# Two-layer attention kernel: a third score tile out of the values' bank, and a new order of each layer's last periods

## The chip, the cores and the metric

One Trainium2 chip, 8 cores. Each core computes 2 of the 16 images and exchanges nothing with the others. The metric is device microseconds of the slowest core, as the median of several runs. The engines are PE (TensorE), DVE (VectorE), ACT (ScalarE), POOL (GpSimd) and SP (SyncE, which issues the transfers).

## The reference

Two residual blocks on `x` of shape (16, 14, 14, 192), each a group normalisation followed by self-attention with 12 heads of 16 channels over 196 tokens:

```
x = x + L0(_gn(x));  x = x + L1(_gn(x))          # _gn: 32 groups of 6 channels, no gain or bias
L0: qkv = x @ qkv_w.T + qkv_b, q and v with a rank-4 addition;  attn = (q*scale) @ k.T
    attn += rel_h(q)[..., None] + rel_w(q)[..., None, :];  softmax;  out = attn @ v;  out @ proj_w.T + proj_b
L1: qkv = x @ w_qkv.T + b_qkv;  q, k, v = layer_norm(dwconv3x3(q|k|v, w_pool), g, b)
    attn as in L0 with 1/4 as scale;  o = attn @ v + q;  o @ w_proj.T + b_proj
```

## The kernel before, in words

Everything is written out by hand for five engines that run their own lists in order and meet at semaphores. Nothing reorders the work.

**Stages.** Per core, G = 2 images (index i): group statistics and projections of layer 0, `attention(0)`, the group normalisation of layer 1 (`group_norm_mean`, `group_norm_var`, `statistics`, `group_norm_spread`, `group_norm_apply`), the projections `tokens_qkv(t, i)` and convolutions `convolve(t)` for q, k, v (t = 0, 1, 2) with their layer norms, the relative positions `relative`, then `attention(1)` and the output.

**Attention.** A layer has 2 images of 12 heads, 24 heads in 6 parts of 4 heads (2 pairs). Scores are computed twice. First by head with queries on the partitions (`scores`; the first four heads by pairs in `scores_first`), for DVE to take the negated row maximum (`maxima`, into `neg_max`). For each part PE transposes these maxima (`transpose_max`), ACT writes them into four rows of `q_aug` (`save_max`), and PE computes the scores again, transposed and with the maximum subtracted (`scores_t`, a pair at a time). ACT takes the exponential (`softmax`, into one of 4 buffers of `probs`), PE multiplies by the values (`values`, a quad of 4 heads at a time, which also gives the sums), ACT copies the quad out (`take_attn`), DVE transposes and inverts the sums (`normalise`), POOL multiplies (the layer-1 tail's last quad: DVE), and PE projects (`project0`, `project_attn`). The order of PE is the list that `attention_steps` makes; DVE's and ACT's orders are their own functions `attention`.

**PSUM.** `bank_a` is two banks, used in turn for `scores` and for projections; `bank_b` is two tiles of two banks for `scores_first`, `scores_t`, and for the transposed maxima (always tile 0); `bank_c` is two banks, used in turn for `values`. A tile is written again only when its reader has counted its `a_done` or `b_done`.

**Keeping PE busy.** `keep_warm` issues matrix products on a tensor of zeros, whose result nobody reads; `WARM` says how many at each place.

**Layer 1's residual.** `project_residual(i, z)` puts the residual (q through the output matrix, and x) of token half z into PSUM: for image 1 ahead of `attention(1)` into `y_ahead`, for image 0 straight into the tile that the projection then adds to, in the middle of part 4 of the attention.

## Time and profile before

| | |
|---|---|
| runs | 129.88 us median of 3 (128.9 to 131.29) |
| the profiled execution | 129.74 us; span of its slowest core (core 7) 127.7 us |
| spans of the 8 cores | 124.3 to 127.7 us |
| PE busy | 112.0 us, 88% of the span |
| DVE, ACT, POOL busy | 74.8, 57.3, 23.0 us |
| chain that ended last | PE 58%, DVE 19%, issue 8%, ACT 8%, DMA 3%, POOL 2% |

The shares are means over stages with different limits, so the rows further down are read by stage. The 2.04 us between span and time lie outside what the change touches. In a row of a timeline, the first number is the start in us from the span's start, the second the stretch that the group of instructions takes up; a group's last matrix product is drawn some 0.25 us long, so the next row can begin before the group's end. The bracket gives the idle time ahead and what ended it. Products in fp32 are counted twice or more in "x".

### The profile page before, as it was taken

Reading aid. Unit: us, or ns where it says so; the run is one execution under the profiler, and the core shown is the slowest. Engines: PE = TensorE matmul, PEld = TensorE weight load, DVE = VectorE, ACT = ScalarE, POOL = GpSimd, SP = SyncE. Lnnn points to the kernel's source line nnn. Section 1 sums busy time; section 2 is a strip of 40 time slices with the busy share of each in tenths; the row PEclk is TensorE's granted clock in tenths of the full one; section 3 lists DMA queues with packets and bytes.
Section 4 is the critical chain, followed back from the end, with each engine's and each line's share of the span. In section 5 each row is a group of like instructions: output and inputs, shape, how many; then the busy total and the mean of one; then the engine's idle time right before and its main releaser. Section 6 shows DMA issues by size and latency. Waiting matters only on the chain.

```text
span 127.7 us, 2392 instructions; the slowest of 8 cores (124.3 to 127.7 us)
## 1 busy us (share of the span) xinstructions
PE 112.0 (88%) x920; PEld 85.7 (67%) x920; DVE 74.8 (59%) x192; ACT 57.3 (45%) x97; POOL 23.0 (18%) x34
## 2 busy tenths in 40 slices
PE   6998999927899998982999999999998789999960
PEld 2553559916677776842577979898695667798730
DVE  5957128506465996454722276799468668963251
ACT  0518574610367877610113051574304878754620
POOL 8970060000000111111000000510006601210110
PEclk9996899998569999999689999999999999999997
DMA  3881007457559860010000000074556000000011
GB/s 86 188 223 51 0 25 212 132 148 223 160 140 272 257 213 10 8 15 9 0 0 0 5 0 0 0 215 142 180 172 191 0 5 3 0 5 0 0 47 47
DMA packets 7050, 10.80 MB, mean 85 GB/s; under 512 B 847, under 2 KB 6209, under 8 KB 7040
## 3 DMA queue, kind: packets, MB, share of 16 engines
q1 hardware_dynamic: 7040, 10.66, 29.6%
q8 instruction: 7, 0.11, 0.3%
q14 instruction: 3, 0.02, 0.1%
HBM read 4.56 MB, written 0.30 MB: 38 GB/s over the span
## 4 chain that ended last, share of the span: by engine, by line
PE 58%; DVE 19%; issue 8%; ACT 8%; DMA 3%; POOL 2%; DVEq 0%
PE bank_b L457 7%; PE bank_a L502 5%; PE bank_b L686 4%; PE bank_b L535 4%; PE bank_a L561 4%; PE bank_a L665 4%; PE bank_c L553 4%; PE bank_b L526 4%; PE bank_b L490 4%; ACT probs L1079 3%; PE bank_a L584 3%; PE bank_a L457 3%; DMA q_aug<-rel 3%; DVE rel L821 3%; ACT q_aug L1057 3%
## 5 line engine op out<-in xcount | busy, mean ns | idle before, releaser
L842 DVE TENSOR_REDUCE neg_max<-bank_a 98x2 f32<-98x392 f32 x40 | 21.0, 558 | 7.5 <-PE bank_a L502 7.1
L1079 ACT ACTIVATE probs<-bank_b 98x784 f32<-98x784 f32 x24 | 19.1, 824 | 11.0 <-PE bank_b L535 10.8
L1215 POOL TENSOR_TENSOR attn<-attn,sums 128x196 f32<-128x196 f32 x11 | 6.6, 600 | 55.2 <-DVE sums L867 55.2
L502 PE MATMUL bank_a<-k_aug,q_aug 128*98 128x196 f32 x80 | 15.2, 290 | 0.7 <-ACT y_ahead L1198 0.4
L535 PE MATMUL bank_b<-q_aug,k_aug 128*98 128x196 f32 x96 | 14.1, 273 | 1.6 <-ACT q_aug L1057 1.6
L457 PE MATMUL bank_b<-idle 128*128 128x512 bf16 (+1 forms) x47 | 13.3, 414 | 1.5 <-DVE idle L967 1.2
L502 PEld LDWEIGHTS bank_a<-k_aug,q_aug 128*98 128x98 f32 x80 | 10.7, 180 | 4.9 <-DVE neg_max L842 2.6
L1057 ACT ACTIVATE q_aug<-bank_b 4x784 fp32r<-4x784 f32 x12 | 9.7, 809 | 8.9 <-PE bank_b L526 8.9
L535 PEld LDWEIGHTS bank_b<-q_aug,k_aug 128*98 128x98 f32 x96 | 11.4, 173 | 2.3 <-ACT q_aug L1057 2.2
L553 PE MATMUL bank_c<-probs,v_aug 128*32 128x196 f32 x192 | 11.3, 334 | 0.0
L490 PEld LDWEIGHTS bank_b<-full,rel_w 96*84 96x84 f32 x112 | 9.8, 162 | 0.7 <-DVE full L953 0.4
L490 PE MATMUL bank_b<-full,rel_w 96*84 96x56 f32 x112 | 10.1, 257 | 0.0
L860 DVE STREAM_TRANSPOSE sums_t<-attn 128x224 f32<-128x224 f32 x12 | 4.9, 406 | 8.1 <-issue 7.0
L457 PEld LDWEIGHTS bank_b<-idle 128*128 128x128 bf16 x47 | 4.7, 112 | 5.7 <-issue 2.5
L526 PE MATMUL bank_b<-head_consts,neg_max 98*4 98x98 f32 x48 | 6.6, 266 | 1.2 <-ACT probs L1079 0.9
L584 PE MATMUL bank_a<-attn,w_o 128*96 128x196 f32 x24 | 5.1, 342 | 2.9 <-POOL attn L1215 2.9
L553 PEld LDWEIGHTS bank_c<-probs,v_aug 128*32 128x32 f32 x192 | 6.2, 109 | 1.2 <-issue 0.5
L1044 ACT ACTIVATE rel<-bank_b 84x392 fp32r<-84x392 f32 x8 | 5.3, 668 | 3.0 <-PE bank_b L490 3.0
L1108 ACT ACTIVATE rstd<-bank_c,eps_gn 96x2 f32<-96x2 f32 (+1 forms) x3 | 0.8, 261 | 12.4 <-PE bank_c L478 12.4
L849 DVE TENSOR_REDUCE neg_max<-bank_b 98x4 f32<-98x784 f32 x4 | 3.7, 972 | 4.3 <-PE bank_b L511 4.3
L584 PEld LDWEIGHTS bank_a<-attn,w_o 128*96 128x96 f32 x24 | 3.5, 162 | 4.0 <-POOL attn L1215 3.4
L821 DVE TENSOR_TENSOR rel<-bank_b,rel 84x392 fp32r<-84x392 f32 x8 | 5.3, 694 | 1.4 <-ACT rel L1044 1.4
(114 smaller groups left out, 184.1 us busy)
## 6 DMA issues: line engine op xcount, KB each, us to landing
conv_w<-in_conv_taps SPq DMA_DIRECT2D x3, 771.8 KB
q_aug<-rel SPq DMA_DIRECT2D x16, 128.6 KB
q_aug<-high SPq DMA_DIRECT2D x8, 147.0 KB
k_aug<-high SPq DMA_DIRECT2D x8, 147.0 KB
q_aug<-low SPq DMA_DIRECT2D x4, 147.0 KB
k_aug<-low SPq DMA_DIRECT2D x4, 147.0 KB
w_o<-in_w_o SPq DMA_DIRECT2D x2, 288.0 KB
w_qkv<-in_w_qkv SPq DMA_DIRECT2D x1, 432.0 KB
```

Source lines behind the costliest of these rows:

```text
L457: mm(tile[:], idle[:, 0:128], idle[:, 0:tile.shape[-1]], start=True, stop=True)
L490: ins = mm(tile_b(use)[0:REL_ROWS, k, n * IC * W:(n + 1) * IC * W], rel_w[:, 2 * layer + axis, H - 1 - at:2 * H - 1 - at, :], src, start=T ...
L502: ins = mm(tile_a(use)[0:HALF, z * T:(z + 1) * T], q_aug[:, n // 2, i, n % 2, z * HALF:(z + 1) * HALF], k_aug[:, n // 2, i, n % 2, :], sta ...
L526: ins = mm(tile_b(use)[0:2 * FP, 0, z * HALF:(z + 1) * HALF], neg_max[:, i, f, z], ident[0:HALF, 0:HALF], start=True, stop=True)
L535: ins = mm(tile_b(use)[0:HALF, m, z * T:(z + 1) * T], k_aug[:, p, i, m, z * HALF:(z + 1) * HALF], q_aug[:, p, i, m, :], start=True, stop=True)
L553: ins = mm(tile_c(quad)[32 * j:32 * j + 32], v_aug[:, z, i, 4 * q + j, :], probs[:, (2 * quad + j // 2) % PROBS, j % 2, z, :], start=(z == ...
L584: ins = mm(tile_a(use)[0:CK, 0:T], w_o[0][:, q, c * CK:(c + 1) * CK], attn[:, i, q, 0:T], start=(q == 0), stop=(q == QUADS - 1))
L821: ins = v.tensor_tensor(lo[:, k].bitcast(F32R), src[:, k], hi[:, k], ALU.subtract)
L842: v.tensor_reduce(neg_max[:, i, n // 4, :, n % 4], tile_a(use)[0:HALF, 0:2 * T].rearrange("p (z t) -> p z t", z=2), AX_X, ALU.max, negate= ...
L1057: s.activation(q_aug[0:2 * FP, f * FP:(f + 1) * FP, i], tile_b(use)[0:2 * FP, 0, 0:T].unsqueeze(1).unsqueeze(1).to_broadcast([2 * FP, FP, ...
L1079: s.activation(probs[0:HALF, pair % PROBS].rearrange("p m z t -> p m (z t)"), tile_b(use)[0:HALF, :, 0:2 * T], ACT.Exp).then_inc(b_done_of ...
L1215: v.tensor_tensor(attn[:, i, q, 0:T], attn[:, i, q, 0:T], sums[:, q, 0:T], ALU.mult).then_inc(attn_ready, 1)
```

## The change

1. **A third tile.** All `values` but the last of a layer go to the first bank of `bank_c`; its second bank becomes tile 2 beside the two of `bank_a`. `scores` and the transposed maxima (`max`) take the three in turn (`TILE_A`); `bank_b` tile 0 is left to `scores_first` and `scores_t`. A quad's `values` now waits until the quad before has been copied out.
2. **ACT's order.** In a part: `save_max`, the second exponential of the part before, `take_attn`, the first exponential of this part (before: `save_max`, `take_attn`, both exponentials).
3. **DVE's order.** `normalise` of a quad one part later (`LAG`), ahead of that part's maxima. The last three `normalise` and DVE's own multiplication of the last quad (now in both layers) follow each other.
4. **PE's last periods.** No `project` for image 0 between the last transposed scores but its first; the other five after the last `values`. In layer 0 the projections of image 1 go to `bank_b`, and both images' `mean` and `var` follow all projections.
5. **Residual.** Image 0's residual is computed into `y_ahead` as well: half 0 ahead of `convolve(2)`, half 1 behind it; image 1's moves behind `scores_first` of `attention(1)`. DVE then adds `y_ahead` for both images, and ACT's `save_y` goes.
6. **Between the layers.** `output_bias` moves from among the group statistics to behind `tokens_qkv(1, 1)`, `tokens_qkv(1, 0)` ahead of `convolve(0)`, DVE's two small preparations of the output weights into the layer norms; `take_qkv(2, 1)` sits between the two `high` of the keys; SP's waits for the rounded parts are by image.
7. **`WARM`.** 8 products ahead of `attention(0)` (was 0), 7 and 4 ahead of the layer norms' transposes (was 1 and 4), none ahead of `convolve(0)` and `convolve(1)` (was 4 each), others by one or two.

```diff
+        ("aug", 0): 8, ("max", 0): 6, ("mean", 1, 0): 2, ("mean", 1, 1): 5, ("var", 1, 0): 0, ("var", 1, 1): 1, ("xn", 1): 3,
+        ("conv", 0): 0, ("conv", 1): 0, ("conv", 2): 4, ("ln", 0): 7, ("ln", 1): 4, ("rel", 1, 0): 0, ("rel", 1, 1): 0,
...
+    steps += [("scoresT", 1, 4), ("scoresT", 1, 5), ("values", 1, 1), ("values", 1, 2), ("project", 0, 1), ("project", 0, 2)]
+    steps += [("project", 1, q) for q in range(QUADS)]
+    if layer == 0:
+        steps += [("mean", 0, 0), ("mean", 1, 0), ("var", 0, 0), ("var", 1, 0)]
...
         def tile_c(quad):
-            return bank_c[:, quad % 2, 0:T]
+            return bank_c[:, int(quad % (G * QUADS) == G * QUADS - 1), 0:T]
...
-            return bank_a[NUM_A[use] % 2]
+            return bank_c[:, 1] if TILE_A[use] == 2 else bank_a[TILE_A[use]]
...
-                if quad >= 2:
-                    pe.wait_ge(attn_taken, quad - 1)
+                if quad % (G * QUADS) < G * QUADS - 1 and quad:
+
+                    pe.wait_ge(attn_taken, quad)
...
+            pe.wait_ge(out_w_ready, 1)
+            project_residual(0, 0)
             convolve(2)
-            pe.wait_ge(out_w_ready, 1)
-            for z in range(2):
-                project_residual(1, z)
+            project_residual(0, 1)
...
-                for part in range(G * PARTS - 1):
+                save_max(layer, 0, 1)
+                softmax(layer, 0, 2)
+                for part in range(1, G * PARTS - 2):
                     save_max(layer, *divmod(part + 1, PARTS))
-                    if part:
-                        take_attn(layer, *divmod(part - 1, QUADS))
-                    for p in range(FP):
-                        softmax(layer, *divmod(FP * (part + 1) + p, PAIRS))
+                    softmax(layer, *divmod(2 * part + 1, PAIRS))
+                    take_attn(layer, *divmod(part - 1, QUADS))
+                    softmax(layer, *divmod(2 * part + 2, PAIRS))
```

**In the order of PE, the middle of an attention (layer 0).** `bank_a0` and `bank_a1` are the score tiles, `bank_c` as target of `k_aug,q_aug` is the third; `head_consts,neg_max` is the transposition of the maxima. Before:

```order
L526 MATMUL bank_b0<-head_consts,neg_max 4x98 x2
L553 MATMUL bank_c<-probs,v_aug 32x196 x8
L502 MATMUL bank_a0<-k_aug,q_aug 98x196 x2
L502 MATMUL bank_a1<-k_aug,q_aug 98x196 x2
L535 MATMUL bank_b0<-q_aug,k_aug 98x196 x4
L502 MATMUL bank_a0<-k_aug,q_aug 98x196 x2
L535 MATMUL bank_b1<-q_aug,k_aug 98x196 x4
L502 MATMUL bank_a1<-k_aug,q_aug 98x196 x2
```

And in the changed kernel:

```order
L561 MATMUL bank_a0<-head_consts,neg_max 4x98 x2
L590 MATMUL bank_c<-probs,v_aug 32x196 x8
L534 MATMUL bank_a1<-k_aug,q_aug 98x196 x2
L534 MATMUL bank_c<-k_aug,q_aug 98x196 x2
L571 MATMUL bank_b0<-q_aug,k_aug 98x196 x4
L534 MATMUL bank_a0<-k_aug,q_aug 98x196 x2
L571 MATMUL bank_b1<-q_aug,k_aug 98x196 x4
L534 MATMUL bank_a1<-k_aug,q_aug 98x196 x2
```

The order is the same; a head's scores now go to a tile last used three uses ago, and the maxima no longer wait for the exponential that empties `bank_b0`.

**In the order of PE, the end of layer 1's attention** (`w_oq,full` and `head_consts,xT`: the residual; `w_o,attn`: the projection). Before:

```order
L535 MATMUL bank_b<-q_aug,k_aug 98x196 x4
L597 MATMUL bank_a<-w_oq,full 98x192
L599 MATMUL bank_a<-head_consts,xT 98x96 x2
L601 MATMUL bank_a<-w_oq,full 98x192
L526 MATMUL bank_b<-head_consts,neg_max 4x98 x2
L553 MATMUL bank_c<-probs,v_aug 32x196 x8
L614 MATMUL bank_a<-w_o,attn 98x192 x4
L535 MATMUL bank_b<-q_aug,k_aug 98x196 x4
L614 MATMUL bank_a<-w_o,attn 98x192 x2
L535 MATMUL bank_b<-q_aug,k_aug 98x196 x4
L553 MATMUL bank_c<-probs,v_aug 32x196 x8
L614 MATMUL bank_b<-w_o,attn 98x192 x2
```

And in the changed kernel:

```order
L571 MATMUL bank_b<-q_aug,k_aug 98x196 x8
L561 MATMUL bank_c<-head_consts,neg_max 4x98 x2
L590 MATMUL bank_c<-probs,v_aug 32x196 x8
L646 MATMUL bank_a<-w_o,attn 98x192 x2
L571 MATMUL bank_b<-q_aug,k_aug 98x196 x8
L590 MATMUL bank_c<-probs,v_aug 32x196 x16
L646 MATMUL bank_a<-w_o,attn 98x192 x4
L646 MATMUL bank_b<-w_o,attn 98x192 x6
```

The residual has left this place, and the last two transposed scores stand behind one projection instead of two and three.

**In the order of PE, between the layers** (`w_o,head_consts` is `output_bias`, `w_qkv,xn_pad` a `tokens_qkv`). Before:

```order
L457 MATMUL bank_b<-idle 128x512 x3
L466 MATMUL bank_c<-mv,chan_consts 96x2
L709 MATMUL bank_c<-w_o,head_consts 32x192 x3
L457 MATMUL bank_b<-idle 128x512
L476 MATMUL bank_c<-mv,chan_consts 96x2
L478 MATMUL bank_c<-gd_sq,chan_consts 96x2
L457 MATMUL bank_a<-idle 128x512 x2
L665 MATMUL bank_a<-w_qkv,xn_pad 126x192 x4
```

And in the changed kernel:

```order
L508 MATMUL bank_a<-mv,chan_consts 96x2
L510 MATMUL bank_a<-gd_sq,chan_consts 96x2
L492 MATMUL bank_b<-idle 128x512 x3
L698 MATMUL bank_a<-w_qkv,xn_pad 126x192 x4
L492 MATMUL bank_b<-idle 128x512 x3
L698 MATMUL bank_a<-w_qkv,xn_pad 126x192 x8
L719 MATMUL bank_b<-conv_in,conv_w 98x48 x16
L698 MATMUL bank_a<-w_qkv,xn_pad 126x192 x4
L742 MATMUL bank_c<-w_o,head_consts 32x192 x3
```

`output_bias` has moved past the first projections and the first convolution.

## Rows read from the trace of the kernel before

**Rows 1.** Core 7: stretch, its us, busy us of each engine, granted clock, DMA.
```profile
27.00:29.00 2.00, 0.00 (x0) 0.00 (x0) 0.00 (x0) 0.00 (x0) 0.00 (x0) 1.00 0.62 187
31.50:37.00 5.50, 5.08 (x27) 3.60 (x25) 3.18 (x7) 2.46 (x3) 0.00 (x0) 0.50 0.47 114
39.00:57.00 18.00, 16.48 (x190) 12.62 (x189) 12.30 (x39) 11.97 (x20) 3.01 (x5) 1.00 0.43 127
58.00:60.00 2.00, 0.02 (x1) 0.03 (x1) 1.17 (x6) 0.00 (x0) 0.60 (x1) 1.00 0.07 8
62.00:64.50 2.50, 2.50 (x9) 1.29 (x8) 1.17 (x8) 0.00 (x0) 0.00 (x0) 0.50 0.00 0
```

**Rows 2.** Timeline of PE, layer 0: start us, us, engine, line, operation, [idle before <-releaser].
```profile
29.15 0.96 PE L511 MATMUL bank_b<-k_aug,q_aug 128*98 128x196 f32 x8 [2.84 <-DMA q_aug<-rel]
...
54.57 0.87 PE L553 MATMUL bank_c<-probs,v_aug 128*32 128x196 f32 x16
...
59.98 0.90 PE L584 MATMUL bank_a<-attn,w_o 128*96 128x196 f32 x4 [2.27 <-POOL attn L1215]
```

**Rows 3.** Timeline of PE, from layer 1's first projection to its end.
```profile
65.78 1.47 PE L665 MATMUL bank_a<-w_qkv,xn_pad 97*126 97x192 f32 x8
...
109.84 0.53 PE L535 MATMUL bank_b<-q_aug,k_aug 128*98 128x196 f32 x4
110.21 0.34 PE L502 MATMUL bank_a<-k_aug,q_aug 128*98 128x196 f32 x2
110.62 0.42 PE L526 MATMUL bank_b<-head_consts,neg_max 98*4 98x98 f32 x3
...
112.79 0.57 PE L597 MATMUL bank_a<-w_oq,full 97*98 97x192 f32 x2
...
113.74 0.66 PE L535 MATMUL bank_b<-q_aug,k_aug 128*98 128x196 f32 x4
...
115.33 0.42 PE L526 MATMUL bank_b<-head_consts,neg_max 98*4 98x98 f32 x3
...
116.42 1.54 PE L614 MATMUL bank_a<-w_o,attn 128*98 128x192 f32 x8
...
120.91 0.87 PE L553 MATMUL bank_c<-probs,v_aug 128*32 128x196 f32 x16
...
123.77 0.89 PE L614 MATMUL bank_b<-w_o,attn 128*98 128x192 f32 x4 [0.46 <-DVE attn L908]
```

**Rows 4.** Timeline of DVE, end of layer 0's attention.
```profile
60.59 0.75 DVE L872 SCALAR_TENSOR_TENSOR xT<-bank_a,chan_consts,xT 96x196 f32<-96x196 f32 x2 [1.34 <-PE bank_a L584]
...
62.20 0.64 DVE L811 TENSOR_SCALAR xn_pad<-xT,gm,rstd 96x196 f32<-96x196 f32 x2
```

**Rows 5.** Timeline of DVE, layer 1.
```profile
80.03 1.27 DVE L953 TENSOR_SCALAR full<-bank_a,chan_consts 96x392 f32<-96x392 f32 x2
...
96.06 1.86 DVE L849 TENSOR_REDUCE neg_max<-bank_b 98x4 f32<-98x784 f32 x2 [0.41 <-PE bank_b L511]
...
107.86 2.14 DVE L842 TENSOR_REDUCE neg_max<-bank_a 98x2 f32<-98x392 f32 x4
...
124.44 0.62 DVE L914 TENSOR_TENSOR y_tok<-bank_b,y_ahead 98x192 f32<-98x192 f32 x2 [0.73 <-PE bank_b L614]
```

**Rows 6.** Timeline of ACT, start of layer 1's attention.
```profile
98.60 0.81 ACT L1057 ACTIVATE q_aug<-bank_b 4x784 fp32r<-4x784 f32 x1 [1.69 <-PE bank_b L526]
...
100.17 1.54 ACT L1079 ACTIVATE probs<-bank_b 98x784 f32<-98x784 f32 x2 [0.25 <-PE bank_b L535]
```

**Rows 7.** The chain that ended last, 60 to 70 us: start us, us, what.
```profile
62.81 2.06 PE bank_c L709 x6
...
68.99 0.86 PE bank_b L457 x4
```

**Rows 8.** The same chain, 121 to 126 us.
```profile
122.22 0.42 DVE sums_t L860
...
123.36 0.37 DVE attn L908
```

More of the change, by code:

```diff
@@ new lines, in attention_steps @@
+    for part in range(parts - 2):
+        fill = [("scores", i, n) for i, n in later_heads(part)]
+        last = part == parts - 3
+        steps += [("max", *divmod(part + 1, PARTS)), ("values", *divmod(part - 1, QUADS)) if part else None,
+                  fill[0], fill[1], ("scoresT", *divmod(2 * part + 2, PAIRS))]
+        steps += [] if last else [fill[2]]
+        steps += [("scoresT", *divmod(2 * part + 3, PAIRS))]
+        steps += [("max", 1, 2), ("values", 1, 0), ("project", 0, 0)] if last else [fill[3]]
@@ L114, in attention_uses_a @@
     for product, i, n in attention_steps(layer):
-        if product == "scores":
-            uses += [("scores", layer, i, n)]
-        elif product == "residual" or (layer == 0 and product == "project" and n == 0):
-            uses += [("proj", layer, i, half) for half in ((n,) if layer else range(2))]
+        if product in ("scores", "max"):
+            uses += [(product, layer, i, n)]
+        elif product == "residual" and n == 0:
+            uses += [("ahead", i)]
+        elif product == "project" and (i, n) == (0, 0):
+            uses += [("proj", layer, i, half) for half in range(2)]
     return uses
@@ L882, in attention @@
                 maxima(layer, range(2 * FP, 2 * FP + 6))
[L883 to L886 removed]
+                for part in range(G * PARTS - 2):
+                    if layer == 0 and part == LAG:
                         dve.wait_ge(sums_padded, 1)
[L888 to L890 removed]
@@ L1082, in attention @@
             def attention(layer):
+                if layer:
+                    save_ahead(1)
                 save_max(layer, 0, 0)
```

265 lines of the change are left out of this document (138 added, 127 removed).

## The prediction

> **What bounds the kernel now.** I read the page's chain first (PE 58%, DVE 19%), then the stretches by clock, then the timelines of the two attentions against each other, since they do the same work in one order and differ in clock and in what is mixed in.
>
> *Clock.* PE stands idle for 2.84 us ahead of layer 0's attention, waiting for the transfers into `q_aug` [rows 1, 2], and from about 31 to 38 us its clock is 0.50, the 1.2 GHz level. It idles again from 58 to 60 us behind the last group statistics [rows 1, 2], and 62 to 64.5 us is at 0.50. Between, at 39 to 57 us, it is at 1.00 although PE is busy in only 16.48 of 18 us. So what precedes each fall is one long idle stretch, not many short ones.
>
> *A part of attention.* A part needs of DVE four heads' maxima, 2.14 us, and one `normalise`, 1.14 us from its first transposition to the next use [rows 5, 8]: 3.3 us. The trace's parts take about that (maxima of parts 4 and 5 are transposed at 110.62 and 115.33, but 1.9 us of residual, 0.95 for each half from 112.79 to 113.74, stand between [rows 3]). Beside it runs a ring over ACT and PE: `save_max` at 98.60, first exponential 1.57 us later, two exponentials in 1.54 us [rows 6], then the next `save_max`: 3.1 us, because the transposed maxima wait for `bank_b` tile 0 and ACT idles while PE makes the transposed scores. Both rings are near 3.2 us; loosening one alone would be worth little.
>
> *The tails.* From the last transposed maxima (115.33) to the last `values` (120.91) are 5.6 us [rows 3], in which three projections and their order stand between ACT's last exponentials. From there to the last addition's end, 124.44 + 0.62 = 125.06, are 4.15 us [rows 3, 5].
>
> **The change, part by part.** I walked the new lists of PE, ACT and DVE against each other, each instruction starting when its list, its operands and its tile allow, with these durations: one head's scores 0.18 us (four products in 0.37, 109.84 to 110.21), a pair's transposed scores 0.37, transposed maxima and `values` together 1.09 (115.33 to 116.42), a projection 0.65 (eight records 1.54, four 0.89) [rows 3]; a head's maxima 0.53, the first two pairs 1.86 [rows 5]; ACT's as above. All at full clock.
>
> *Layer 1's attention*, counted from its first maxima (96.06 before [rows 5]):
> - The first `save_max` comes at 2.8 instead of 2.54, since image 1's residual (1.9 us) now stands on PE behind the first scores, mostly under the 1.86 us of the first maxima.
> - The transposed maxima of part 4 come at 13.8 instead of 14.56 (110.62). With three tiles PE no longer waits for the maxima of the head before last, and ACT no longer waits for transposed scores, because one exponential lies between `save_max` and the one that needs them. What is left is DVE: 1.86, sixteen heads at 0.53 and one `normalise` are 11.5 us of work, and 2.3 us of start-up where DVE waits for scores. So this part of the change is worth 0.75 us.
> - Part 5: four heads and one `normalise`, 3.2 us later, at 17.0 instead of 19.27 (115.33). The missing residual gives 1.5 of it.
> - Then `save_max` at 17.6 and, behind `values` and one projection (1.09 + 0.65), the transposed scores at 18.8, the last two exponentials from 19.4 to 20.9, the last `values` at 20.9 instead of 24.85: 3.9 us gained.
> - The end: PE has five projections behind the last `values`, 0.8 + 4 x 0.65 = 3.4 us until the last begins, while DVE needs 2.86 us (120.91 to 123.77) for its inversion and multiplication. So PE is late by 0.55 us, and with 0.67 and 0.62 us to the end of the additions [rows 3, 5] the attention takes 25.6 instead of 29.0 us. Gain **3.4 us**. ACT's former `save_y` is 0.6 us on DVE now, under PE's projections.
>
> *Layer 0's attention.* The same list without the residual: the last `values` 20.5 us after the first maxima (29.75, 0.6 behind the first product [rows 2]), at 50.3 instead of 54.57. Of these 4.25 us the clock has some 1.5: eight products of zeros at 0.215 us (four take 0.86 [rows 7]) fill 1.7 of the 2.84 us of idle time and end ahead of the transfers. If they ran at half clock, 3.4 us, they would end some 1.1 us late.
>
> *Between the layers.* The projections end at 50.3 + 0.8 + 5 x 0.65 = 54.4. DVE has multiplied the last quad by 53.15; each image's residual and statistics take it 1.61 us (60.59 to 62.20 [rows 4]), to 56.4; two spreads, the variance product, ACT's root and the first normalisation, each 0.15 to 0.65 us and in series, take 1.85: first `tokens_qkv` at 58.25 instead of 65.78 [rows 3]. Gain **7.5 us**, the 4.25 in it. Before, the 2.06 us of `output_bias` [rows 7] lay here, at half clock. Its price at full clock, 1.03, is paid later: from the first `tokens_qkv` to the keys' and queries' affine step (80.03 [rows 5]) were 14.25 us. Three `tokens_qkv`, their three warm products and `convolve(0)` now come ahead of DVE's layer norm, which then has its former length; 14.6 us. Loss **0.35 us**. The seven warm products (1.5 us) ahead of the transposes end when the scaled queries are ready; cover gone, they cost up to 1 us.
>
> *Ahead of layer 1's attention*: one half of the residual (0.95) and four warm products stand ahead of `convolve(2)` in place of five, 0.4 us late on PE; behind it stands one half instead of two of image 1's, 1 us early; DVE, which reduces and centres the convolution first, has its first maxima at the same distance: 0. The transfers of the keys start at most 0.2 us earlier; not late by more than the 1 us that DVE leaves.
>
> *Sum*: 7.5 - 0.35 + 3.4 = 10.55 us. Such a walk finds each wait it looks for and none that it doesn't; after a wait PE's first group takes up to 0.2 us more than in a run. I take 0.5 off: 10.05. Against the profiled 129.74 us that is **119.7 us**; its 129.74 is the runs' median (129.88) within 0.15.
>
> The Trainium skill, page "TensorE: Matmul & The Clock Gate", section "A second HAM failure mode: psum-queue depth-cycling", speaks against the change: going round through PSUM banks left PE with short idle gaps often enough for its clock to swing. In this case's trace the two-tile round runs 39 to 57 us at 1.00 with 8% of gaps; by the rule the three-tile round could fall to half clock, a rival below. The same page, section "HAM oscillation — how this bites in real kernels", reports that a deeper round of PSUM buffers gave nothing there; by it the 0.75 us of the round would be 0, which is a rival too.
>
> **Rivals.**
> 1. *The round gives nothing.* DVE is as near to a bound (3.3 us a part) as the ACT ring. For it: DVE's maxima and `normalise` in rows 5 are nearly gapless. Against: DVE now has two parts without `normalise`. Without the 0.75 us in both attentions, and with another 0.5 in the start-up of each, 2 to 2.5 us go: 122.
> 2. *A clock fall remains.* Idle 58 to 60 us was followed by one; the new list has no PE idle time above 1 us, but one core in eight is enough. Price: the two falls of before cost about 1.5 us and, for 2.06 + 1.05 us of work in 62 to 65 us, half of that; and the warm products may come late by 1.1. 1.5 to 2.6 us: 121.7.
> 3. *Slower than before*: the ring closes over three engines. DVE's `normalise` of a quad now stands ahead of the maxima of parts 4 and 5; it waits for `take_attn`, which stands on ACT behind a `save_max` and an exponential, which wait for earlier maxima. My walk has the copy 1.4 and 2 us ahead of DVE. If it came later than DVE by more than that, a part would be serial: maxima 2.14, transposition 0.55, `save_max` 0.81, exponential 0.8, copy 0.3, `normalise` 1.14, 5.7 us in place of 3.2; in six parts of the two layers 15 us, against a gain of 10: 134. It decides when ACT falls 1.4 us behind in every part; ACT is busy 11.97 of 18 us [rows 1], so unlikely.
> 4. *The change doesn't do what it says*: the tiles are in the order as named; only a tile whose wait is always met by others' (rival 1) would make it idle.
>
> **How the numbers follow.** Forecast 0.66, rival 1 0.15, rival 2 0.14, both 0.03, rival 3 0.02. The range: down to 117.6, if the 0.5 is not lost and the 10 to 14 us stretch of the start, which the change leaves alone, is at full clock on all cores in these runs (core spans differ by 3.4 us); up to 123.4 for rivals 1 and 2 with their upper prices. Within 2% of before (what a measurement of this kernel tells from no change), 127.3 to 132.5, needs two thirds of the sum to fail: 0.03; slower 0.02; faster 0.95.
>
> **What would show it.** Right: clock 1.00 from 29 to 60 us; first `save_max` of layer 1 some 0.3 us later after the first maxima, but the last `values` 20.5 to 21.5 us after them in both layers; first `tokens_qkv` near 58 us; y's last addition some 25.6 us after layer 1's first maxima, with PE, not DVE, waited for. Wrong: ACT waiting for transposed scores as before, DVE idle ahead of `normalise`, a stretch at 0.50 in the attention, or seven warm products ending after the scaled queries are there.

## The result, and the profile after

The changed kernel takes **118.35 us** (median of 4 runs, 117.55 to 119.7) against 129.39 us for the kernel before in the same session; the ratio is 0.915, interval 0.902 to 0.929. A second measurement of it gave 119.2 us and 0.921 (0.913 to 0.929). In some executions, whatever the kernel, cores of one die show a lower granted clock and the time is longer; the medians hold these executions, the ratios leave them out. The profiled execution took 117.75 us, its slowest core's span 115.7 us (core 0; the others 114.4 to 115.5).

The two attentions and what stands around them repeat to some 0.1 us over cores and runs, unless the clock falls. So I cut each core's time at seven marks of its timelines: DVE's first maxima of layer 0, the last `values`, the first `tokens_qkv`, DVE's first affine step into `full`, the first maxima of layer 1, the last `values`, the end of y's last addition. Distances in us, before on core 7 and after on core 0, the cores of the two profile pages:

| | start | maxima 0 to values | to tokens | to `full` | to maxima 1 | to values | to y's end | y's end |
|---|---|---|---|---|---|---|---|---|
| before | 29.77 | 24.80 | 11.21 | 14.25 | 16.03 | 24.85 | 4.15 | 125.06 |
| after | 28.44 | 20.23 | 8.06 | 14.89 | 16.34 | 20.50 | 4.70 | 113.16 |
| difference | -1.33 | -4.57 | -3.15 | +0.64 | +0.31 | -4.35 | +0.55 | -11.90 |

The other cores of after have 20.41 to 20.49 in the sixth column; of before, four cores have 10.05 in the third and four 11.2 to 11.3.

The page of after, core 0: busy us by engine, the granted clock in 40 slices, the chain that ended last.

```profile
PE 105.9 (91%) x919; PEld 83.1 (72%) x923; DVE 75.8 (66%) x196; ACT 56.2 (49%) x96; POOL 22.4 (19%) x33
...
PEclk9999999999999999999999999999999999999999
...
PE 68%; DVE 13%; ACT 6%; DMA 4%; issue 4%; SPq 2%; DVEq 0%
```

PE's share of the chain rose from 58% to 68%, DVE's fell from 19% to 13%; no slice of the clock is below 9.

Stretches of core 0, in the columns of [rows 1]:

```profile
31.50:37.00 5.50, 5.02 (x54) 4.02 (x54) 4.14 (x8) 3.78 (x6) 0.00 (x0) 1.00 0.76 186
39.00:48.60 9.60, 9.03 (x117) 6.95 (x116) 7.28 (x24) 8.24 (x15) 2.33 (x4) 1.00 0.57 178
60.00:64.00 4.00, 4.00 (x41) 4.00 (x40) 0.00 (x0) 0.98 (x2) 0.00 (x0) 1.00 0.02 4
```

Both stretches that stood at 0.50 stand at 1.00; in 31.5 to 37 us PE has 54 records where it had 27. The same at the start of layer 0, PE's timeline, which answers to [rows 2]:

```profile
25.68 1.67 PE L492 MATMUL bank_a<-idle 128*128 128x512 bf16 x7 [0.81 <-DMA q_aug<-rel]
27.83 0.94 PE L543 MATMUL bank_b<-k_aug,q_aug 128*98 128x196 f32 x8 [0.47 <-issue]
```

The eight warm products (this row counts seven records, those of six other cores eight) end 0.5 us ahead of the first scores. These start 2.76 us after SP has issued the last of image 0's transfers, at 25.07 us; on core 7 of before that distance is 2.88 us, so I take the transfers to set the start still.

A part in the middle of layer 1's attention, PE (answers to 109.84 to 110.62 in [rows 3]):

```profile
98.66 0.41 PE L561 MATMUL bank_c<-head_consts,neg_max 98*4 98x98 f32 x3
...
99.00 0.83 PE L590 MATMUL bank_c<-probs,v_aug 128*32 128x196 f32 x13
99.76 0.61 PE L534 MATMUL bank_a<-k_aug,q_aug 128*98 128x196 f32 x4
100.20 0.53 PE L571 MATMUL bank_b<-q_aug,k_aug 128*98 128x196 f32 x4
100.57 0.34 PE L534 MATMUL bank_c<-k_aug,q_aug 128*98 128x196 f32 x2
100.86 0.58 PE L571 MATMUL bank_b<-q_aug,k_aug 128*98 128x196 f32 x4
101.28 0.34 PE L534 MATMUL bank_a<-k_aug,q_aug 128*98 128x196 f32 x2
101.56 0.42 PE L561 MATMUL bank_a<-head_consts,neg_max 98*4 98x98 f32 x3
```

One part is 2.90 us (98.66 to 101.56), and no row has an idle time in brackets (they begin at 0.15 us). DVE in the same stretch, which answers to 107.86 in [rows 5]:

```profile
97.33 0.57 DVE L876 TENSOR_REDUCE neg_max<-bank_a 98x2 f32<-98x392 f32 x1 [0.88 <-PE bank_a L534]
...
99.26 0.41 DVE L894 STREAM_TRANSPOSE sums_t<-attn 128x224 f32<-128x224 f32 x1
...
100.27 1.00 DVE L876 TENSOR_REDUCE neg_max<-bank_a 98x2 f32<-98x392 f32 x2
...
102.15 0.41 DVE L894 STREAM_TRANSPOSE sums_t<-attn 128x224 f32<-128x224 f32 x1
```

DVE needs 2.89 us a part with `normalise` (99.26 to 102.15), four heads in 1.88 and `normalise` in 1.01. It waits for PE for 0.88 us just ahead of this. Two engines are full at the same length, PE all the way through. ACT isn't; it waits once a part, and no longer for transposed scores as in before (0.52 to 0.76 us a part there) but for the transposed maxima:

```profile
102.09 0.82 ACT L1088 ACTIVATE q_aug<-bank_a 4x784 fp32r<-4x784 f32 x1 [0.46 <-PE bank_a L561]
102.82 0.80 ACT L1116 ACTIVATE probs<-bank_b 98x784 f32<-98x784 f32 x1
```

The end, PE and DVE, answering to 115.33 to 123.77 in [rows 3] and 124.44 in [rows 5]:

```profile
104.31 0.50 PE L561 MATMUL bank_c<-head_consts,neg_max 98*4 98x98 f32 x4
104.68 0.87 PE L590 MATMUL bank_c<-probs,v_aug 128*32 128x196 f32 x16
105.48 0.89 PE L646 MATMUL bank_a<-w_o,attn 128*98 128x192 f32 x4
106.08 1.03 PE L571 MATMUL bank_b<-q_aug,k_aug 128*98 128x196 f32 x8
107.04 0.87 PE L590 MATMUL bank_c<-probs,v_aug 128*32 128x196 f32 x16
108.46 0.87 PE L590 MATMUL bank_c<-probs,v_aug 128*32 128x196 f32 x16 [0.55 <-ACT probs L1116]
109.27 1.54 PE L646 MATMUL bank_a<-w_o,attn 128*98 128x192 f32 x8
110.64 2.11 PE L646 MATMUL bank_b<-w_o,attn 128*98 128x192 f32 x12
```

```profile
112.54 0.62 DVE L947 TENSOR_TENSOR y_tok<-bank_b,y_ahead 98x192 f32<-98x192 f32 x2 [0.75 <-PE bank_b L646]
```

From the last transposed maxima to the last `values` are 4.15 us (104.31 to 108.46) where there were 5.6; the projections then follow without a gap, and DVE waits for them.

Between the layers, DVE (answers to 80.03 in [rows 5]), with the places to which the experiments come back:

```profile
69.38 0.96 DVE L977 TENSOR_TENSOR ln_out<-ln_x,ln_rstd 98x768 f32<-98x768 f32 x1 [0.28 <-ACT ln_rstd L1150]
70.37 0.96 DVE L955 TENSOR_REDUCE ln_sum<-bank_b 98x48 f32<-98x768 f32 x1
71.62 1.27 DVE L986 TENSOR_SCALAR full<-bank_a,chan_consts 96x392 f32<-96x392 f32 x2 [0.29 <-PE bank_a L732]
...
73.98 1.28 DVE L1052 TENSOR_SCALAR w_o<-w_o,head_consts 128x576 f32<-128x576 f32 x1
```

and PE's:

```profile
69.72 1.46 PE L492 MATMUL bank_a<-idle 128*128 128x512 bf16 x6
71.01 0.84 PE L732 MATMUL bank_a<-head_consts,ln_out 98*96 98x98 f32 x8
...
82.24 1.03 PE L492 MATMUL bank_b<-idle 128*128 128x512 bf16 x4
83.10 2.90 PE L719 MATMUL bank_c<-conv_in,conv_w 126*98 126x48 f32 x32
```

The scaled queries are there at 70.34 us (69.38 + 0.96), but the transposes start behind the warm products, at 71.01. ACT's last copy that `convolve(2)` needs ended at 81.98, and behind half 0 of the residual four more warm products (0.86 us, 82.24 to 83.10) stand ahead of it.

### The profile page after: what moved, and what is told of

It is laid out like the page before. It is cut to its first block, busy times and chain, and to the rows that moved or that the text cites. A ratio compares the mean times of both kernels' runs of the same rounds, so it can differ in the third digit from the quotient of the medians.

```text
span 115.7 us, 2399 instructions; the slowest of 8 cores (114.4 to 115.7 us)
## 1 busy us (share of the span) xinstructions
PE 105.9 (91%) x919; PEld 83.1 (72%) x923; DVE 75.8 (66%) x196; ACT 56.2 (49%) x96; POOL 22.4 (19%) x33
## 4 chain that ended last, share of the span: by engine, by line
PE 68%; DVE 13%; ACT 6%; DMA 4%; issue 4%; SPq 2%; DVEq 0%
PE bank_b L571 8%; PE bank_c L590 7%; PE bank_b L719 5%; PE bank_a L698 5%; PE bank_a L598 5%; PE bank_a L492 4%; PE bank_a L534 4%; DMA head_consts<-in_head_consts 3%; PE bank_b L492 3%; PE bank_b L522 3%; ACT probs L1116 3%; PE bank_c L719 2%; PE bank_c L561 2%; DVE rel L855 2%; SPq L410 2%
## 5 line engine op out<-in xcount | busy, mean ns | idle before, releaser
L876 DVE TENSOR_REDUCE neg_max<-bank_a 98x2 f32<-98x392 f32 x28 | 15.2, 559 | 4.1 <-PE bank_a L534 4.0
L590 PE MATMUL bank_c<-probs,v_aug 128*32 128x196 f32 x192 | 11.3, 334 | 1.1 <-ACT probs L1116 1.1
L492 PE MATMUL bank_b<-idle 128*128 128x512 bf16 x30 | 9.6, 445 | 1.2 <-DVE idle L1000 1.2
L534 PE MATMUL bank_a<-k_aug,q_aug 128*98 128x196 f32 x56 | 9.8, 267 | 0.1
L1088 ACT ACTIVATE q_aug<-bank_c 4x784 fp32r<-4x784 f32 x6 | 4.9, 816 | 7.5 <-PE bank_c L561 7.5
L534 PEld LDWEIGHTS bank_a<-k_aug,q_aug 128*98 128x98 f32 x56 | 6.9, 163 | 2.0 <-issue 1.4
L876 DVE TENSOR_REDUCE neg_max<-bank_c 98x2 f32<-98x392 f32 x12 | 6.7, 556 | 0.1
L492 PE MATMUL bank_a<-idle 128*128 128x512 bf16 x22 | 5.4, 379 | 1.4 <-DMA q_aug<-rel 0.8
L955 DVE TENSOR_REDUCE ln_sum<-bank_b 98x48 f32<-98x768 f32 x2 | 1.9, 958 | 7.1 <-PE bank_b L719 7.1
L1277 POOL TENSOR_TENSOR low<-full,high 96x392 fp32r<-96x392 f32 x2 | 2.0, 1024 | 22.4 <-ACT high L1224 22.4
L492 PEld LDWEIGHTS bank_b<-idle 128*128 128x128 bf16 x31 | 3.2, 115 | 4.3 <-issue 1.9
```

Of the source, the lines that this page charges most:

```text
L492: mm(tile[:], idle[:, 0:128], idle[:, 0:tile.shape[-1]], start=True, stop=True)
L534: ins = mm(tile_a(use)[0:HALF, z * T:(z + 1) * T], q_aug[:, n // 2, i, n % 2, z * HALF:(z + 1) * HALF], k_aug[:, n // 2, i, n % 2, :], sta ...
L590: ins = mm(tile_c(quad)[32 * j:32 * j + 32], v_aug[:, z, i, 4 * q + j, :], probs[:, (2 * quad + j // 2) % PROBS, j % 2, z, :], start=(z == ...
L876: v.tensor_reduce(neg_max[:, i, n // 4, :, n % 4], tile_a(use)[0:HALF, 0:2 * T].rearrange("p (z t) -> p z t", z=2), AX_X, ALU.max, negate= ...
```

## The experiments

Each kernel is cut at the same marks. Where cores agree one number stands. Each stage distance comes from one profiled execution with its eight cores. The ratios of three kernels (all banks as before, `normalise` one part earlier, work in place of warm products) come out some 0.01 higher than they would beside the others: the kernel before counts with 128.3 us in their session, and with 129.0 to 129.9 in the others. The stage distances don't depend on it.

**The changed kernel a second time.** 

> The changed kernel itself, as the measure for the others on this chip. Same as its first timing: ratio to before 0.91 to 0.92, span 115 to 117 us; both theories expect the stage distances of its first profile: layer 1's first maxima to the last values 20.5 us, layer 0's 20.2 us, last values of layer 0 to the first projection of layer 1 8.1 us.


119.2 us, ratio 0.921 (0.913 to 0.929); every stage as in the table, within 0.1 us. Its slowest core (116.6 us) is one that starts at 29.45 us, with a granted clock of 0.983 over the span; the others stand at 114.5 to 115.9.

**No warm products ahead of layer 0's attention.**
```diff
-        ("aug", 0): 8, ("max", 0): 6, ...
+        ("aug", 0): 0, ("max", 0): 6, ...
```


> The changed kernel with no products of zeros ahead of layer 0's attention (8 before). Theory A (the idle stretch ahead of layer 0's attention makes the clock fall, and the products prevent it): a stretch at 0.50 of some 6 us from about 2 us after the attention starts, as in the kernel before; layer 0's first maxima to last values 21.5 to 22 us instead of 20.2, total 1.3 to 1.8 us slower. Rival (the clock stays up for another reason, or the low clock lies under DVE's work): within 0.5 us of the changed kernel.


119.97 us, ratio 0.9265 (0.919 to 0.934). Layer 0's attention is 20.23 us on five cores, as with the warm products, and 22.22, 21.90 and 20.61 on cores 3, 0 and 4. The stretch 28 to 32 us, of core 3 and then of core 5:

```profile
28.00:32.00 4.00, 3.94 (x22) 2.89 (x21) 2.83 (x5) 0.60 (x1) 0.00 (x0) 0.50 0.76 197
```
```profile
28.00:32.00 4.00, 2.15 (x22) 1.90 (x22) 2.32 (x4) 0.00 (x0) 0.00 (x0) 1.00 0.77 217
```

and the first scores of the same two cores:

```profile
27.33 1.61 PE L543 MATMUL bank_b<-k_aug,q_aug 128*98 128x196 f32 x8 [2.50 <-DMA q_aug<-rel]
```
```profile
29.06 0.95 PE L543 MATMUL bank_b<-k_aug,q_aug 128*98 128x196 f32 x8 [2.74 <-DMA q_aug<-rel]
```

At 0.50 PE is busy 3.94 us with 22 records, at 1.00 2.15 us with as many; they aren't quite the same ones, as core 5 starts 1.7 us later, but the first scores are, and take 1.61 against 0.95 us. PE's wait for the transfers ahead of it was 2.50, 2.81 and 2.89 us on the three cores whose clock fell (3, 4 and 0), and 2.60 to 3.13 us on the five that kept it. So an idle time of this length is not always followed by a fall. In both profiled executions of the changed kernel, with the warm products, all eight cores are alike.

**The warm products alone, on the kernel before.**
```diff
-        ... ("rel", 0, 1): 0, ("aug", 0): 0,
+        ... ("rel", 0, 1): 0, ("aug", 0): 8,
```


> The kernel before with the one number of the table changed: 8 products of zeros ahead of layer 0's attention. Theory A (the low clock of that attention costs what it takes longer than at full clock): no stretch at 0.50 from 31 to 38 us, layer 0's first maxima to last values 23.0 to 23.5 us instead of 24.8, the rest unchanged, total 1.2 to 1.8 us faster than before. Rival (the old order is bound by DVE and ACT, so PE's clock matters less): under 0.5 us.


127.97 us, ratio 0.989 (0.980 to 0.999): the total alone tells little of so small a gain, the stages do. Layer 0's attention is 23.26 us on all cores where core 7 of before had 24.80 (its other cores 24.68 to 24.96, but core 4 23.69), with the clock at 1.00 from 28 to 37 us: the clock is worth **1.54 us** there. The second fall between the layers stayed on five cores (11.1 to 11.2 us on four and 12.62 on one, against 10.05 on three); on the four it costs 1.1 us, in before 1.2.

**Two tiles for scores in the new order.** The third bank takes only transposed maxima.
```diff
-    elif use[0] == "max" and use[2:] in ((0, 0), (G - 1, PARTS - 1)):
+    elif use[0] == "max":
...
-        turn = 2
+        turn = 1
...
-        tiles = 3 if use[0] in ("scores", "max") else 2
-        turn = (turn + 1) % tiles
+        turn = (turn + 1) % 2
```


> The changed kernel with the scores on two tiles in turn; the second bank of bank_c holds the transposed maxima alone, so these still don't share a tile with the transposed scores. Theory A (the third tile for scores is worth little, since DVE is the bound of a part): 0.3 to 0.8 us more in each attention, total 0.6 to 1.6 us slower. Rival (the three-tile round carries the gain of the attention): over 2 us in each attention, total 4 us or more slower.


120.52 us, ratio 0.9305 (0.922 to 0.939). The attentions take 20.90 and 21.09 us: the third score tile is worth **0.67 and 0.68 us**.

**All banks as before, in the new order.** Scores on `bank_a`, transposed maxima on tile 0 of `bank_b`, `values` alternating.
```diff
-            return bank_c[:, int(quad % (G * QUADS) == G * QUADS - 1), 0:T]
+            return bank_c[:, quad % 2, 0:T]
...
-    TILE_B[use] = use[-1] % 2
+    TILE_B[use] = 0 if use[0] == "max" else use[-1] % 2
...
```


> The changed kernel's order of work, with the banks of the kernel before: scores on the two tiles of bank_a, transposed maxima in tile 0 of bank_b again, quads of values alternating between the two banks of bank_c. Nothing is left out. Theory A, the banks are worth the third tile and no more: last values 20.9 us behind the first maxima in layer 0 and 21.1 in layer 1, as with two tiles for scores, and the time 120.5. Theory B, the transposed maxima in bank_b are the larger cost, since their tile is free only when an exponential has read the transposed scores before them: each of the three parts with a full round is longer by up to 0.5 us more, last values at 22.0 to 22.5 in both layers, and the time 122 to 123. Theory C, one bank for all values costs something that the third tile hid: last values below 20.9.


121.51 us, ratio 0.947 (0.940 to 0.955). The attentions take 21.51 and 21.70 us (core 4 22.4 in layer 0, with a lower clock): all the bank changes together are worth 1.28 us a layer. Against the kernel with two score tiles this one differs by 0.6 us; two things differ there, the place of the maxima and the `values` in two banks again, and no run parts them. The row below speaks for the maxima, theory B's mechanism at about half of its price. PE's timeline of this kernel, layer 1:

```profile
96.33 0.35 PE L531 MATMUL bank_a<-k_aug,q_aug 128*98 128x196 f32 x2
96.86 0.42 PE L558 MATMUL bank_b<-head_consts,neg_max 98*4 98x98 f32 x3 [0.18 <-ACT probs L1112]
```

The transposition stands still until an exponential has emptied `bank_b`; in after PE has no idle time in front of it (101.56 above).

**ACT's order as before.**
```diff
+                softmax(layer, 0, 3)
                 for part in range(1, G * PARTS - 2):
                     save_max(layer, *divmod(part + 1, PARTS))
-                    softmax(layer, *divmod(2 * part + 1, PAIRS))
                     take_attn(layer, *divmod(part - 1, QUADS))
                     softmax(layer, *divmod(2 * part + 2, PAIRS))
+                    softmax(layer, *divmod(2 * part + 3, PAIRS))
...
```


> The changed kernel with ACT's order in a part as before: save_max, take_attn, both exponentials. Theory A (the gain inside the parts is from the exponential put between save_max and the one that waits for transposed scores, not from the tile): ACT idles for transposed scores again, 0.3 to 0.5 us a part, so 1 to 2 us more in each attention. Rival (DVE bounds the parts, ACT has slack): under 0.3 us in each attention.


118.72 us, ratio 0.916 (0.907 to 0.925); 20.35 and 20.54 us. The exponential between `save_max` and the next is worth 0.12 us a layer, nearly nothing. ACT's timeline of this kernel, core 0, layer 1:

```profile
102.84 1.54 ACT L1116 ACTIVATE probs<-bank_b 98x784 f32<-98x784 f32 x2 [0.48 <-PE bank_b L571]
```

The wait for transposed scores is back, 0.48 us in each of the middle parts, as theory A said, and costs next to nothing, since ACT is not what a part waits for. The prediction's reason for a good part of the 0.75 us falls with this.

**DVE's `normalise` one part earlier, between the heads.**
```diff
-LAG = 2
+LAG = 1
...
+                    heads = [NH * i + n for i, n in later_heads(part)]
+                    maxima(layer, heads[0:2])
...
-                    maxima(layer, [NH * i + n for i, n in later_heads(part)])
+                    maxima(layer, heads[2:4])
```


> The changed kernel with VectorE normalising a quad one part earlier, between the first two and the last two heads of a part, as in the kernel before. Nothing is left out. Theory A, the lag of two parts is what keeps VectorE from waiting for values and ScalarE's copy of them: with a lag of one it stands still for the copy, part 1 to part 3 are longer by some 0.3 us each, and the last values are at 21.0 to 21.3 in both layers; the time 119.5 to 120.5. Theory B, the copy has landed by then, VectorE's work in a part is the same, and nothing changes: last values at 20.2 and 20.4. Theory C, the normalising of the last quads begins a part earlier, so the end is shorter: the last values at 20.0 or less, or the distance from them to y below 4.70.


119.46 us, ratio 0.928 (0.914 to 0.942); 20.49 and 20.68 us, so the lag is worth 0.26 us a layer, in size between theories A and B. DVE's timeline of this kernel:

```profile
97.19 0.56 DVE L876 TENSOR_REDUCE neg_max<-bank_c 98x2 f32<-98x392 f32 x1
97.67 0.41 DVE L894 STREAM_TRANSPOSE sums_t<-attn 128x224 f32<-128x224 f32 x1
...
98.68 2.08 DVE L876 TENSOR_REDUCE neg_max<-bank_a 98x2 f32<-98x392 f32 x4
```

Theory A's wait isn't there: DVE has no idle time ahead of the first transposition. By the list there is one `normalise` more, three instead of two, ahead of the last maxima, in a stretch in which DVE has nothing to spare; I take that for the cost, and no run took it apart.

**The projections among the last exponentials.**
```diff
-                  ("project", 0, 0)] if last else [fill[3]]
-    steps += [("scoresT", 1, 4), ("scoresT", 1, 5), ("values", 1, 1), ("values", 1, 2), ("project", 0, 1), ("project", 0, 2)]
+                  ("project", 0, 0), ("project", 0, 1)] if last else [fill[3]]
+    steps += [("scoresT", 1, 4), ("project", 0, 2), ("scoresT", 1, 5), ("values", 1, 1), ("values", 1, 2)]
```


> The changed kernel with the projections of image 0 back between the last transposed scores, as before. Theory A (their place set when ACT's last exponentials start): the last values 0.8 to 1.2 us later in both layers; at the end some 0.4 us of it comes back in layer 1, since PE has two projections less behind the last values. Total 0.8 to 1.8 us slower. Rival (PE's work is only moved about; the end waits for PE's sum of work): within 0.3 us.


120.46 us, ratio 0.934 (0.925 to 0.943). The last `values` come at 21.22 and 21.36 us, **1.0 us** later in layer 0 and 0.95 in layer 1; in layer 1 the end is 4.14 instead of 4.70 us, which gives 0.56 back. In layer 0 nothing comes back, since DVE's chain of residual and statistics sets that stretch (8.05 us in every changed version).

**One projection between the last two quads of values.**
```diff
-    steps += ... ("values", 1, 1), ("values", 1, 2), ("project", 0, 1), ...
+    steps += ... ("values", 1, 1), ("project", 0, 1), ("values", 1, 2), ...
```


> The changed kernel with one projection of image 0 moved from behind the last values to between the last two values, where PE waits 0.5 us for the last exponential. Theory A (in layer 1 PE is late by 0.55 us at the end): last values 0.1 us later, last values to the end of the additions 4.1 instead of 4.7 us, so 0.4 to 0.5 us faster; in layer 0 DVE's list sets the time, 0 to 0.1 us slower. Rival (PE's total sets both): 0.5 us in both layers.


118.99 us, ratio 0.920 (0.912 to 0.9285). The last `values` come 0.27 us later in both layers, and layer 1's end is 4.16: PE's wait of 0.55 us for the last exponential is filled with a projection that holds it for 0.82 us (107.58 to 108.40 in this kernel). Net 0 over both layers, 0.27 if it is done in layer 1 alone.

**Image 0's residual back in part 4.**
```diff
-        steps += [] if last else [fill[2]]
+        steps += ([("residual", 0, 0), ("residual", 0, 1)] if layer else []) if last else [fill[2]]
...
-            project_residual(0, 0)
             convolve(2)
-            project_residual(0, 1)
...
```


> The changed kernel with both halves of image 0's residual back in the middle of part 4 of layer 1's attention (ahead of its second transposed scores), now through y_ahead and ACT. Theory A (its 1.9 us of PE stand on the path there): layer 1's first maxima to last values 1.5 to 2.2 us longer; ahead of that attention 0 to 0.5 us shorter, since convolve(2) starts a microsecond earlier; total 1.2 to 2.0 us slower. Rival (PE has slack in the part, as DVE is the bound): under 0.7 us.


121.59 us, against 129.85 before (0.936 by division, without an interval). The first maxima of layer 1 come 1.0 us earlier (15.34 us after `full`), the last `values` 2.4 us later after them (22.8; 25.8 on core 3, whose clock from 85 to 100 us was 0.79 on average, 0.50 at first). PE's timeline:

```profile
102.45 0.57 PE L632 MATMUL bank_a<-w_oq,full 97*98 97x192 f32 x2 [0.60 <-DVE neg_max L874]
```

The 1.9 us of products stand on the path, and 0.6 more, since their tile is one that DVE still reads. Net the move is worth **1.4 us**.

**Work in place of warm products.** `output_bias` takes the place of five warm products among the statistics; DVE scales `w_o` right behind it; seven other warm products go; in layer 1 one projection stands between the last `values`.
```diff
-        steps += [("mean", 0, 0), ("mean", 1, 0), ("var", 0, 0), ("var", 1, 0)]
+        steps += [("mean", 0, 0), ("bias", 0, 0), ("mean", 1, 0), ("var", 0, 0), ("var", 1, 0)]
...
+            v.tensor_scalar(w_o[1][:], w_o[1][:], gv1, None, ALU.mult).then_inc(out_w_ready, 1)
             channel_sums(0)
             centre(0)
...
             centre(1)
-            v.tensor_scalar(w_o[1][:], w_o[1][:], gv1, None, ALU.mult).then_inc(out_w_ready, 1)
...
-                    keep_warm(bank_b[0][:, 1], WARM["xn", 1])
+                    keep_warm(bank_b[0][:, 1], 0 if i else WARM["xn", 1])
...
```


> Five edits on the changed kernel, between the layers and at its end, each to be read from the distances of its own stage; nothing is left out. The products of the output bias stand in place of the five warm products ahead of image 1's mean; VectorE scales w_o directly behind the bias, where GpSimd is idle and VectorE waits for the convolution; the three warm products between the token products of image 0 and image 1 and the four ahead of the convolution of the values are gone; in layer 1 project(0,1) stands between the last two quads of values. From rows: output bias 1.09 us, the warm products 0.65 and 0.87, the scaling 1.28 with GpSimd at work. Theory A, all of these lie on the path: first token product to full queries 13.6 to 14.0 (14.89 in the changed kernel), full queries to first maxima of layer 1 15.0 to 15.5 (16.34), last values to the end of y 4.15 (4.70) with the last values 0.27 later; the time 2.3 to 2.8 us below the changed kernel, 115.7 to 116.2. Theory B, they lie in waits that something else ends (the squares, ScalarE's copies): under 1 us of gain in all. Theory C, without the warm products TensorE's clock falls to one half behind the convolutions: the stretch to the first maxima of layer 1 becomes 17 us or more, and the time 119 to 121.


116.68 us, ratio 0.909 (0.900 to 0.918). On three cores the stage to `full` is 13.87 us (14.89 in after), to the first maxima 15.13 on all (16.34), the last `values` 20.68, the end 4.15: theory A in its stages, 2.5 us in sum. On the other five cores the stage to `full` is 15.54 us: the fall of theory C, one stage ahead of where it had it. The second convolution and two-us stretches behind its start, core 0 and then core 2:

```profile
64.98 3.31 PE L723 MATMUL bank_b<-conv_in,conv_w 126*98 126x48 f32 x32 [0.67 <-ACT conv_in L1172]
...
66.00:68.00 2.00, 2.00 (x23) 2.00 (x22) 1.35 (x1) 0.58 (x2) 0.00 (x0) 0.85 0.00 0
68.00:70.00 2.00, 2.00 (x7) 0.82 (x7) 1.83 (x2) 0.00 (x0) 0.00 (x0) 0.50 0.00 0
```
```profile
64.58 2.94 PE L723 MATMUL bank_b<-conv_in,conv_w 126*98 126x48 f32 x32 [0.67 <-ACT conv_in L1172]
...
66.00:68.00 2.00, 1.94 (x20) 1.65 (x21) 1.32 (x2) 0.58 (x2) 0.00 (x0) 1.00 0.00 0
68.00:70.00 2.00, 2.00 (x16) 1.54 (x15) 1.96 (x3) 0.00 (x0) 0.00 (x0) 1.00 0.00 0
```

All eight cores have the same idle 0.67 us ahead of the convolution, where `output_bias` stood in the changed kernel; the clock of five falls behind it, that of three doesn't. The scaling, on DVE of core 2:

```profile
56.58 0.52 DVE L1048 TENSOR_SCALAR w_o<-w_o,head_consts 128x576 f32<-128x576 f32 x1
```

**The same with three warm products in that gap.**
```diff
-        ("conv", 0): 0, ("conv", 1): 0, ("conv", 2): 0, ...
+        ("conv", 0): 0, ("conv", 1): 3, ("conv", 2): 0, ...
```


> The kernel with work in place of warm products, and one edit more: three warm products ahead of the second convolution, where TensorE stood idle for 0.67 us between the last token products and ScalarE's copy of them, and behind which the granted clock fell on five of the eight cores (first token product to full queries 15.54 there, 13.87 on the other three). Nothing is left out. Three of them last about 0.65 us at full clock, so they end with the wait. Theory A, the idle 0.67 us is what the clock fell after: the stretch is 13.9 on all eight cores, all other stages as without them, and the time some 1.5 us below the kernel with work alone, 114.8 to 115.5. Theory B, the warm products that were taken out ahead of it let the clock fall, not this gap: some cores stay at 15.5, and the time at 116.5. Theory C, three are too long and hold the convolution back: 14.0 to 14.2 on all cores.


116.83 us, ratio 0.897 (0.893 to 0.900). That ratio is the lowest, but the time is not below the 116.68 us of the kernel without these three products: the executions that count in the ratios average 116.6 us for both, and only the kernel before differs, 129.9 against 128.3 us. So the expected 1.5 us did not come in the time. In the profiled execution the stage to `full` is 13.87 us on all eight cores, as theory A had it, and y's end comes at 109.9 to 110.5 us on seven cores (111.8 to 113.2 in after). In its five other executions one to four cores again have a mean granted clock of 0.985 or less; at which place is not known, as only one is profiled. Two more things keep the profiled time above the expected 115.5. One core started at 29.84 us, as one or two did in other kernels, and is the slowest. And layer 1's attention is 20.67 us on one core, but 20.75 to 21.22 on the others. PE's timeline of core 2, and below it the same row of core 2 without the three products:

```profile
84.28 0.94 PE L545 MATMUL bank_b<-k_aug,q_aug 128*98 128x196 f32 x8 [0.56 <-DMA k_aug<-low]
```
```profile
83.40 1.03 PE L545 MATMUL bank_b<-k_aug,q_aug 128*98 128x196 f32 x8
```

The first scores now wait for the last transfer of image 0's keys, which SP issues until 81.81 us; in the kernel without the three products it is 81.00 us, and nothing waits. The 0.8 us arise further ahead, where one issue into `q_aug` lasts 2.38 instead of 0.59 us; why is open. On all eight cores layer 1's attention is the longer, the later the first scores start, counted from the start of the residual's last row ahead of them: 0.19 us for 20.67, 1.05 us for 21.22.

## Why the prediction was right, and where its reasons were not

The forecast was 119.7 us and the range 117.6 to 123.4; 118.35 lies in it. Point by point:

- **The sum of the stages** was 10.55 us; measured between the first maxima and y's end it is 10.57 (11.90 less the 1.33 of the start). That they agree to 0.02 is luck. Up to the first `tokens_qkv` 7.5 us were forecast and 7.72 came, to `full` -0.35 and -0.64, to the first maxima 0 and -0.31, in layer 1's attention with its end 3.4 and 3.80: errors of 0.2 to 0.4 us a stage that cancel.
- **The rest of the time.** The 1.9 us by which the profiled gain (11.99) exceeds the forecast 10.05 are the start (1.33, which the change leaves alone), the allowance of 0.5, which nothing used up, and 0.1 outside. The start is chance: some executions have a core that begins at 29 to 30 us, others none. For the time to stay within 2% of before, three quarters of the 10.05 us (7.6) would have had to fail, not two thirds as the prediction has it.
- **Clock.** That it would stay at 1.00 was right for the two profiled executions, and 1.5 us was its price (1.54 measured). But the reading that one long idle stretch precedes each fall doesn't hold: 0.67 us was followed by a fall on five cores, and 2.60 to 3.13 us passed without one on five others. The argument against rival 2, no idle time above 1 us, was thus weaker than it looked; in the profiled executions the rival didn't come about.
- **Two reports on PSUM rounds.** The three-tile round runs at 1.00 with PE busy 9.03 of 9.60 us, and the third tile gives 0.67 us a layer. The Trainium skill's page "TensorE: Matmul & The Clock Gate", section "A second HAM failure mode: psum-queue depth-cycling", tells of a kernel whose clock swung in such a round; this trace doesn't show it. The same page of the Trainium skill, section "HAM oscillation — how this bites in real kernels", tells of no further gain from double buffering in PSUM; here the deeper round did gain.
- **A part.** I took DVE as its bound, 3.2 us, from heads at 0.53 and `normalise` at 1.14 us. The rows have 0.47 and 1.01, and 2.90 us, and PE is just as full. The prediction's own rows said as much: 4.71 us between the maxima of parts 4 and 5, less 1.9 of residual, are 2.8, not 3.3. By my own durations PE's list is 2.55 us (1.09 + 4 x 0.18 + 2 x 0.37 [rows 3]); a single head's scores between transposed ones take 0.28 us (101.28 to 101.56). The transposed maxima of part 4 came at 13.60 us after the first maxima (13.8 forecast), those of part 5 at 16.35 (17.0).
- **The banks and ACT's order.** Forecast 0.75 us for both together. Undone alone, the third tile gives 0.67, ACT's order 0.12, and the other bank changes another 0.6, which I had not priced apart. The reason given for ACT's order was right in what ACT waits for (0.48 us a part, gone in after) and wrong in that it matters. The gain at the transposed maxima of part 4 was 0.96 us (14.56 to 13.60), near the 0.75, because a term that was taken too large met one that was left out. Whether the order would have been worth more with the old banks was not tried.
- **DVE's lag** was only a danger in the prediction (rival 3). It is worth 0.26 us a layer; the serial ring never closed, and in the version with the shorter lag neither.
- **The ends.** Last `values` at 20.9 and 20.5 us forecast, 20.50 and 20.23 measured; the residual's move 1.5 us in part 5 and 0 ahead, measured 2.4 and a loss of 1.0, net 1.4. The end was 4.7 us, as forecast, with PE late. The first `save_max` of layer 1 came at 2.73 us after the first maxima (2.8 forecast, 2.54 before); three warm products fewer stand ahead of it than in before, `("max", 1)` 3 for 6, which the list of the change puts under "one or two" and no run took apart.
- **Between the layers.** From the last `values` to the first `tokens_qkv` 7.95 us were forecast, 8.06 measured. To `full` a loss of 0.35 forecast, 0.64 measured: the seven warm products were taken to end with the scaled queries, at 70.34 us, but hold the transposes until 71.01, one of the signs of being wrong that the prediction names, and DVE stands idle for 0.29 us. From there to the first maxima no change was forecast, 0.31 was lost. Unpriced there were the scaling of `w_o` at 1.28 us, 0.76 more than before, and four warm products of 0.86 us that begin when the copy that `convolve(2)` needs is done; without both the stage is 1.21 us shorter (16.34 to 15.13).

Undone one at a time the parts of layer 1's attention give 2.4 (residual), 0.95 (projections), 1.27 (banks), 0.26 (lag) and 0.13 us (ACT), 5.0 us in sum where the whole stage gained 4.35 to 4.43: they overlap. In layer 0 they give 1.54 (clock), 1.0, 1.28, 0.26 and 0.12, 4.2 of 4.57; the other 0.4 us were not tied to one part. The changes between the layers, 3.15 us, hold the second clock fall with some 1.15; how the rest divides was not tried in the old order. In the new one the kernel with work in place of warm products has `output_bias` among the statistics again, where five warm products stood, and the stretch is 8.05 us all the same: its place alone gives nothing there as long as filler stands in its stead.

## What to carry to other kernels

A walk of the new lists with durations from rows gave each stage to 0.4 us or better, but not the reasons; undoing one part at a time did, and showed that the banks named first in the change bring a quarter of its gain (1.28 us in each layer, of 10.57 us in all). An engine's idle time says nothing of what its removal is worth: ACT's wait of 0.48 us a part was removed for 0.12 us a layer. Warm products are free only where they end inside a wait: those that outlive it, or that begin when the operand is ready, are on the path. Real work that has to be done anyway, here a bias product, can fill the same place, but it leaves a gap where it stood. Cut every core at the same marks before comparing totals: a median of the slowest core hides 0.3 us steps that the marks resolve.

## What the runs showed of the hardware that was not expected

- **DVE beside POOL.** The scaling of `w_o` (128x576 on DVE) took 0.52 us with POOL idle, at 56.58 us above and at 67.23 us in before, and 1.28 us at 73.98 us in after, where POOL's timeline has

```profile
72.94 2.00 POOL L1277 TENSOR_TENSOR low<-full,high 96x392 fp32r<-96x392 f32 x2 [22.38 <-ACT high L1224]
```

The operands are the same. The Trainium skill, page "SBUF — State Buffer", section "Who interferes with whom", says that such a DVE instruction can take the port pair that it shares with POOL, and that whichever comes second then stands still; the rows agree, with 0.76 us lost on DVE.

- **The clock is not settled by the idle time in front of it.** The same 0.67 us of idle time, at the same place of the same program, was followed by a fall on five cores and not on three; where the fall came, it cost 1.67 us. With three warm products in the gap no core of the profiled execution fell there. Ahead of layer 0's attention, too, waits of 2.50 to 2.89 us were followed by a fall on three cores, and 2.60 to 3.13 us were not on five.
